# VectorE's small operations read one SBUF tile or PSUM, and the engines' orders are made anew, in a kernel of four graph layers

**Profile.** How to read it: one execution, slowest core, us unless ns; L and a number is a source line. 1 busy time by engine, 2 the same in 40 slices (tenths; PEclk the granted TensorE clock), 3 DMA queues, 4 the chain that set the end, 5 groups by cost and what they waited for, 6 DMA issues and landing times. The chain is left out here.

```text
span 259.0 us, 5460 instructions; the slowest of 8 cores (256.7 to 259.0 us)
## 1 busy us (share of the span) xinstructions
PE 239.6 (93%) x1890; PEld 205.7 (79%) x1890; DVE 215.4 (83%) x576; ACT 154.6 (60%) x323; POOL 120.2 (46%) x173
## 2 busy tenths in 40 slices
PE   6998899999999999999999999999979999989960
PEld 4677688899799889878978899879858898866850
DVE  0478989988999899997989987899996897987565
ACT  2284787485856966377556646766462657565550
POOL 1026355437508275450744262056672465782542
PEclk9999799999999999999999999999988999999996
DMA  5995310821003002000010010020100000101012
GB/s 134 296 274 169 84 43 4 239 48 59 4 23 82 0 0 63 1 20 4 13 51 0 3 41 24 0 65 0 41 3 0 32 11 3 41 1 43 1 41 81
DMA packets 10029, 13.20 MB, mean 51 GB/s; under 512 B 785, under 2 KB 8082, under 8 KB 9746
## 3 DMA queue, kind: packets, MB, share of 16 engines
q1 hardware_dynamic: 10002, 12.86, 17.1%
HBM read 10.76 MB, written 2.10 MB: 50 GB/s over the span
## 5 line engine op out<-in xcount | busy, mean ns | idle before, releaser
L598 POOL TENSOR_TENSOR var_eps<-mean_var,eps 128x2 f32<-128x2 f32 x31 | 7.3, 236 | 60.3 <-DVE mean_var L1122 60.2
L785 ACT ACTIVATE x<-res,shift,rstd 128x256 f32<-128x256 f32 x32 | 17.4, 594 | 15.4 <-DVE shift L1140 15.4
L1646 PE MATMUL psum<-wk_hi,xT_hi 128*128 128x258 f32 (+1 forms) x64 | 24.4, 381 | 0.5 <-DVE wts L1185 0.5
L602 POOL TENSOR_TENSOR rstd<-var_eps,minus_half 128x2 f32<-128x2 f32 x31 | 21.7, 698 | 2.4
L1646 PE MATMUL psum<-wk_lo,xT_hi 128*128 128x258 f32 (+1 forms) x64 | 22.1, 345 | 0.0
L1646 PE MATMUL psum<-wk_hi,xT_lo 128*128 128x258 f32 (+1 forms) x64 | 22.0, 343 | 0.0
L1140 DVE SCALAR_TENSOR_TENSOR shift<-mean_var,rstd 128x2 f32<-128x2 f32 x31 | 15.6, 505 | 7.0 <-POOL rstd L602 6.8
L1132 DVE TENSOR_TENSOR att<-psum,adjT 128x512 f32<-128x512 f32 x32 | 20.6, 679 | 0.4 <-PE psum L1713 0.3
L1646 PE MATMUL psum<-w_hi,zT_hi 128*128 128x256 f32 x64 | 19.0, 297 | 0.1
L1646 PE MATMUL psum<-w_hi,zT_lo 128*128 128x256 f32 x64 | 18.0, 282 | 0.0
L1646 PE MATMUL psum<-w_lo,zT_hi 128*128 128x256 f32 x64 | 18.0, 281 | 0.0
(11 more groups left out here) (210 smaller groups left out, 838.6 us busy)
## 6 DMA issues: line engine op xcount, KB each, us to landing
xt_in<-in_xt SPq DMA_DIRECT2D x8, 256.0 KB, 3.1
x<-in_x SPq DMA_DIRECT2D x8, 256.0 KB, 3.7
out<-wts SPq DMA_DIRECT2D x7, 256.0 KB, 2.2
vec<-in_v SPq DMA_DIRECT2D x3, 384.0 KB, 4.4
wts<-in_w SPq DMA_DIRECT2D x1, 1028.0 KB, 9.1
wts<-in_w SPq DMA_DIRECT2D x1, 1027.5 KB, 12.1
adjT<-in_adj_t SPq DMA_DIRECT2D x8, 128.0 KB, 5.9
adjN<-in_adj SPq DMA_DIRECT2D x8, 128.0 KB, 2.6
```

The lines of the kernel that those rows point to most:

```text
L598: pool.tensor_tensor(var_eps[k][:, :], mean_var[k][:, :, 1], (eps4 if k == 1 else eps)[:, :], ALU.add) \
L602: pool.tensor_tensor(rstd[k][:, :], var_eps[k][:, :], minus_half[:, :], ALU.pow) \
L785: act.activation(dst[:, g, :], res[k][:, g, :], ACT.Identity, scale=rstd[k][:, g:g + 1], bias=shift[k][:, g:g + 1]).then_inc(sem(f"x{k + 1 ...
L1646: last = pe.matmul(dst, a, r, start=b == 0 and j == 0, stop=b == len(lhs) - 1 and j == 2)
```

**Starting point.**

| what | value |
|---|---|
| median of 3 runs | 260.57 us (260.52 to 260.64) |
| the profiled execution: its time, its span | 260.77 us, 259.0 us |
| spans of the 8 cores | 256.7 to 259.0 us |
| TensorE matmul (PE) busy | 239.6 us (93%), 1890 instructions |
| VectorE (DVE) busy | 215.4 us (83%), 576 instructions |
| ScalarE (ACT) busy | 154.6 us (60%), 323 instructions |
| GpSimd (POOL) busy | 120.2 us (46%), 173 instructions |
| first matmul; matmuls after 252.0 us | 2.06 us; none |
| granted clock of TensorE, 26 to 52 us and 182 to 208 us | 0.93; in the other stretches of 26 us 1.00 |

**Reference program.**

```python
# layer 0: 8 heads of 32 features
Xp = X @ Wp + bp;  Xc = Xp @ C^T (by head)
out = relu(tanh(A * (Xc Xp^T)) Xp)
# layer 1: hypergraph convolution, twice, hidden size 512
prop(y) = Dn * (H (Be * (H^T y)))          # Dn, Be: inverse degrees, 0 where a degree is 0
out = prop(layernorm(relu(prop(x W1^T) + b1)) * gamma + beta) W2^T ... + b2 + x
# layer 2: attention with leaky relu, three hops
e = leaky_relu(sj + si + ab, 0.2);  T = A*exp(e) / rowsum(A*exp(e))
out = relu(X Wk0 + T X Wk1 + T T X Wk2 + biases)
# layer 3: gated, attention from sigmoid features
xg = x * sigmoid(deg*Wd + bd);  QK = sigmoid(xg Wqk^T + bqk)
s = (QK QK^T) * A;  out = relu((s/rowsum(s)) xg Wl^T + bl + xg Wr^T)
```

**Patch.** The shift becomes a product over three columns (mean, rstd, -1) of one tile `norm`, with stride 2. The degrees and the column for sj are read from PSUM instead of their copies in SBUF. Prelu and exp of layer 2 work in place in the PSUM bank of `si`, and alpha is taken from there. The sums that scale by row (hop2, mix) are written back to PSUM, and the relu with the residual reads them there. `ones_r`, the operand of the warm-up matmuls, is filled by VectorE itself. So the banks of si, hop2, prop, mix_0 (and y0 by another step) are emptied by another step:

```diff
-    "hop2": "hop2_read",          -    "y0_0": "y0_read_0",   -    "y0_1": "y0_read_1",
+    "hop2": "res2",               +    "y0_0": "sj",          +    "y0_1": "sj",
-    "mix_0": "mix_read_0",        -    "si": "e_pre",         -    "prop": "prop_read",
+    "mix_0": "res3_1",            +    "si": "alpha",         +    "prop": "node_r",
```

All planned times in `PLAN` and all banks in `BANK` are new. Warm-up matmuls go from 24 to 17. The 1 MB of weights `w_2` is loaded later (planned behind the third load of x transposed instead of ahead of it), and the loads of adjacencies are spread anew. A few lines of it:

```diff
-    "adj_loaded": [238, 322, 732, 948, 1647, 1689, 4069, 4111],
-    "once_w_2": [406],
+    "adj_loaded": [196, 280, 948, 2257, 2299, 5016, 5184, 8135],
+    "once_w_2": [906],
     "warm_up": [
-        0, 23, 46, 69, 413, 436, 588, 611, 634, 860, 883, 906, 1307, 21624, 21647, 21670, 22293, 22953, 22976,
-        22999, 23022, 23045, 23068, 23091],
+        0, 23, 46, 69, 92, 115, 862, 961, 984, 1007, 1100, 1123, 1146, 1528, 1551, 1574, 22249],
```

The code:

```diff
         x2, x3 = [sb("x2_0", [P, G, D]), sb("x2_1", [P, G, D])], [late2[:, 0, :, :], sb("x3_1", [P, G, D])]
         res = [sb("res0", [P, G, D]), sb("res1", [P, G, D]), late2[:, 1, :, :], late3[:, 1, :, :]]
         stats = [sb(f"stats{k}", [P, G, 6]) for k in range(LAYERS)]
-        mean_var = [sb(f"mean_var{k}", [P, G, 2]) for k in range(LAYERS)]
+        norm = sb("norm", [P, LAYERS, G, 6])
+        mean_var = [norm[:, k, :, 0:2] for k in range(LAYERS)]
         var_eps = [sb(f"var_eps{k}", [P, G]) for k in range(LAYERS)]
-        rstd = [sb(f"rstd{k}", [P, G]) for k in range(LAYERS)]
+        rstd = [norm[:, k, :, 2] for k in range(LAYERS)]
         shift = [sb(f"shift{k}", [P, G]) for k in range(LAYERS)]
 
         xT0_hi = [sb(f"xT0_hi{k}", [P, NC, G, P], F32R) for k in range(2)]
...
         y12 = sb("y12", [P, G, 2 * D + 1])
         y0 = sb("y0", [P, G, D + 2])
         sj = sb("sj", [P, G])
-        e_arg = late2[:, 2, :, 0:P]
-        e_exp = wts0[:, G * D:G * D + G * P].rearrange("p (g n) -> p g n", g=G)
         alpha = sb("alpha", [P, G, P])
         row_s, row_r = sb("row_s", [P, G]), sb("row_r", [P, G])
         hop1, xg = sb("hop1", [P, G, D]), sb("xg", [P, G, D])
 
         early = sb("early", [P, 3, NC, D])
         w2_f = early[:, 1:3, :, :].rearrange("p a c d -> p (a c) d")
-        gate, qk, mix = early[:, 0, :, :], early[:, 1, :, :], early[:, 2, :, :]
+        gate, qk = early[:, 0, :, :], early[:, 1, :, :]
         qk = qk.rearrange("p c (g n) -> p c g n", g=G)
         xg_hi, xg_lo = sb("xg_hi", [P, NC, G, P], F32R), sb("xg_lo", [P, NC, G, P], F32R)
         scores = sb("scores", [P, G, P])
...
                 pool.memset(ones[:, :], 1.0)
                 pool.memset(minus_half[:, :], -0.5)
                 pool.memset(eps[:, :], LN_EPS)
+                pool.memset(norm[:, :, :, 4:5], -1.0)
                 pool.memset(eps4[:, :], LN_EPS / 4)
                 pool.memset(y12[:, :, 2 * D:2 * D + 1], 1.0).then_inc(sem("consts"), 1)
                 pool.wait_ge(sem("consts"), 3)
...
 
 
             def e_pre_step(n, p):
-                if p == 0:
-                    act.wait_ge(sem("wk12_lo"), 1)
-                    act.wait_ge(sem("wk0_lo"), 1)
-                wait(act, "e_exp", p)
                 wait(act, "si", n)
                 wait(act, "sj", n)
                 for g in range(G):
-                    last = act.activation(e_arg[:, g, :], ps("si", p)[:, g * P:(g + 1) * P], ACT.Prelu,
-                                          bias=sj[:, g:g + 1], alpha=0.2)
+                    e_arg = ps("si", p)[:, g * P:(g + 1) * P]
+                    last = act.activation(e_arg, e_arg, ACT.Prelu, bias=sj[:, g:g + 1], alpha=0.2)
                 last.then_inc(sem("e_pre"), 1)
 
 
             def e_exp_step(n, p):
                 wait(act, "e_pre", n)
-                if p == 0:
-                    wait(act, "xcT", PLAIN_XC)
-                wait(act, "alpha", p)
-                act.activation(e_exp[:, :, :], e_arg[:, :, :], ACT.Exp).then_inc(sem("e_exp"), 1)
+                e_arg = ps("si", p)[:, 0:G * P]
+                act.activation(e_arg, e_arg, ACT.Exp).then_inc(sem("e_exp"), 1)
 
 
             def edge_w_step(n, p):
...
             def y0_read_0_step(n, p):
                 wait(act, "y0_0", n)
                 wait(act, "hop2_read", p)
-                wait(act, "sj", p)
                 wait(act, "si", p)
                 act.activation(y0[:, 0, :], ps("y0_0", p)[:, 0:D + 2], ACT.Copy).then_inc(sem("y0_read_0"), 1)
 
...
             def y0_read_1_step(n, p):
                 wait(act, "y0_1", n)
                 wait(act, "hop2_read", p)
-                wait(act, "sj", p)
                 wait(act, "si", p)
                 act.activation(y0[:, 1, :], ps("y0_1", p)[:, 0:D + 2], ACT.Copy).then_inc(sem("y0_read_1"), 1)
 
...
                 return t[:, :].unsqueeze(1).to_broadcast(shape)
 
             def degrees(p):
-                return prop[p][:, 0:G * (P + 1)].rearrange("p (g n) -> p g n", g=G)[:, :, P:P + 1]
+                return ps("prop", p)[:, 0:G * (P + 1)].rearrange("p (g n) -> p g n", g=G)[:, :, P:P + 1]
 
             def lo(dst, src, hi_part, name):
                 return dve.tensor_tensor(dst, src, hi_part, ALU.subtract).then_inc(sem(name), 1)
...
             def shift_of(k, n, p):
                 wait(dve, f"rstd{k}_1", n)
                 wait(dve, f"x{k + 1}_1", p)
-                dve.scalar_tensor_tensor(out=shift[k][:, :], in0=mean_var[k][:, :, 0], scalar=-1.0,
-                                         in1=rstd[k][:, :], op0=ALU.mult, op1=ALU.mult) \
-                    .then_inc(sem(f"shift{k}"), 1)
+                dve.tensor_reduce(shift[k][:, :], norm[:, k, :, 0:6:2], AX.X, ALU.mult).then_inc(sem(f"shift{k}"), 1)
 
             def read_y1(g, n, p):
                 wait(dve, f"y1_{g}", n)
...
                 if p == 0:
                     dve.wait_ge(sem("wk12_lo"), 1)
                 wait(dve, "hop2", n)
-                wait(dve, "x3_1", p)
                 wait(dve, "y0_bias", n)
                 for g in range(G):
-                    at = g
-                    last = dve.scalar_tensor_tensor(out=res[2][:, g, :], in0=ps("hop2", p)[:, g * D:(g + 1) * D],
-                                                    scalar=row_r[:, at:at + 1], in1=y0[:, g, 0:D],
+                    hop2 = ps("hop2", p)[:, g * D:(g + 1) * D]
+                    last = dve.scalar_tensor_tensor(out=hop2, in0=hop2, scalar=row_r[:, g:g + 1], in1=y0[:, g, 0:D],
                                                     op0=ALU.mult, op1=ALU.add)
                 last.then_inc(sem("hop2_read"), 1)
 
...
 
             def res2_step(n, p):
                 wait(dve, "hop2_read", n)
-                dve.scalar_tensor_tensor(out=res[2][:, :, :], in0=res[2][:, :, :], scalar=0.0, in1=x2[p % 2][:, :, :],
+                wait(dve, "x3_1", p)
+                dve.scalar_tensor_tensor(out=res[2][:, :, :], in0=ps("hop2", p).rearrange("p (g d) -> p g d", g=G),
+                                         scalar=0.0, in1=x2[p % 2][:, :, :],
                                          op0=ALU.max, op1=ALU.add).then_inc(sem("res2"), 1)
 
 
...
 
             def mix_read_0_step(n, p):
                 wait(dve, "attn_1", n)
-                wait(dve, "res3_1", p)
                 wait(dve, "r_bias", n)
                 for g in range(G):
-                    dve.scalar_tensor_tensor(out=mix[:, g, :], in0=ps(f"mix_{g}", p)[:, 0:D],
+                    dve.scalar_tensor_tensor(out=ps("mix_0", p)[:, g * D:(g + 1) * D], in0=ps(f"mix_{g}", p)[:, 0:D],
                                              scalar=att_r[:, g:g + 1], in1=rz3[:, g, 0:D],
                                              op0=ALU.mult, op1=ALU.add).then_inc(sem(f"mix_read_{g}"), 1)
 
...
                     dve.wait_ge(sem("wlr_lo"), 1)
                 wait(dve, "mix_read_1", n)
                 wait(dve, "x4_1", p)
-                dve.scalar_tensor_tensor(out=res[3][:, :, :], in0=mix[:, :, :], scalar=0.0, in1=x3[p % 2][:, :, :],
+                dve.scalar_tensor_tensor(out=res[3][:, :, :], in0=ps("mix_0", p).rearrange("p (g d) -> p g d", g=G),
+                                         scalar=0.0, in1=x3[p % 2][:, :, :],
                                          op0=ALU.max, op1=ALU.add).then_inc(sem("res3"), 2)
 
 
...
                     dve.wait_ge(sem("e_const"), 1)
                 wait(dve, "y0_read_1", n)
                 wait(dve, "e_pre", p)
-                dve.tensor_scalar(sj[:, :], y0[:, :, D], e_const[:, 0:1], None, ALU.add).then_inc(sem("sj"), 1)
+                for g in range(G):
+                    last = dve.tensor_scalar(sj[:, g:g + 1], ps(f"y0_{g}", p)[:, D:D + 1], e_const[:, 0:1], None, ALU.add)
+                last.then_inc(sem("sj"), 1)
 
 
             def zT_lo_0_step(n, p):
...
                 wait(dve, "e_exp", n)
                 wait(dve, "hop2", p)
                 wait(dve, f"adj{p % 2}_loaded", p // 2 + 1, 16)
-                dve.tensor_tensor(alpha[:, :, :], e_exp[:, :, :], adjT[p][:, :, :], ALU.mult) \
+                dve.tensor_tensor(alpha[:, :, :], ps("si", p)[:, 0:G * P].rearrange("p (g n) -> p g n", g=G),
```

(216 more changed lines are left out.)

**Estimate beforehand.** The prediction took TensorE to bound the kernel through the middle. With 3.3 us from its waits and 0.5 us from the tail, 260.6 - 3.8 = 256.8 us, range 252.8 to 260.8 us.

**Outcome.** New time over old: 0.9526, so faster.

The changed kernel takes 248.36 us (247.39 to 249.06, 4 runs), the kernel before beside it 260.61 us (260.52 to 260.85): a ratio of 0.9526, with a 95% interval of 0.9493 to 0.9559, 12.25 us faster.

A forecast was written before the change was run, and what follows sets the result against it.

The forecast's parts named there:

- what holds the shift, and how much of VectorE's time it takes: Shift on VectorE: long ones put down to GpSimd working on the same memory; without hold-ups 10.7 us of VectorE go.
- the total taken from VectorE: All changed VectorE operations together: 18 us of its 215.4 us go.
- alpha and the sums that are read in PSUM: VectorE's alpha and the sums from PSUM: an estimated 2 us less.
- sj: VectorE's sj: from 624 ns to two short ones of about 150 ns, 2.6 us less in all.
- node_r: VectorE's node_r: from 501 to about 160 ns, 2.7 us less in all.
- most of it is off the path: Most of the 18 us taken from VectorE was said not to move the kernel's end.
- the waits of TensorE that are named after x, xg and hop: TensorE's waits of 2.5, 1.5 and 1.2 us, with about 1.5 us smaller: 3.3 of 6.7 us given back.
- the order and the rest: New order, counted together with the shorter operations: 3.3 us of TensorE's waits given back.
- the earlier warm-up: First warm-up matmul, at the start: gives nothing by itself, as the first product waits for its weights.
- The tail: The last 7.1 us, in which no matmul runs: 0.5 us less.
- waits for banks held longer: Banks of si, hop2, prop, mix_0: if TensorE waits 1 us in most of eight pairs, 263 us; slower overall 0.17.

**Why the prediction was wrong.**

**The main cause.** The shift (minus the mean times rstd, 128x2), computed by VectorE from two operands in SBUF, was held up by GpSimd: 13 of 31 took 0.5 to 2.3 us instead of 0.16 us, each until a GpSimd instruction that had started earlier ended. Changed alone in the old order, to a product over three columns of one tile, it took the kernel from 260.76 to 251.97 us: 8.8 us, where the whole change gave 12.25 us. About 2 of the 8.8 us are TensorE's clock, which fell behind the longest of these hold-ups.

**Right: what holds the shift, and how much of VectorE's time it takes.** The prediction put the gap between a median of 160 ns and a mean of 505 ns down to GpSimd working on the same memory, and forecast 10.7 us less. With that shift changed alone VectorE's busy time fell from 215.4 to 205.5 us, by 9.9 us. With three of GpSimd's sums cut from 512 to 16 columns and VectorE left as it was, the long shifts fell from 13 to 8. The Trainium skill ("SBUF — State Buffer", section "Who interferes with whom") says that a VectorE instruction with two SBUF inputs contends with a GpSimd instruction that reads SBUF, while one with at most one SBUF input does not, outside the modes in which VectorE uses two ports, nor does a `tensor_reduce`; its section "Summary: rules for kernel authors" says that the second to issue blocks until the first has finished. The traces agree for the shift: none of the 31 new ones is over 161 ns, neither in the kernel after nor with the shift alone, where one starts 0.07 us into a GpSimd instruction of 2.39 us; and with both inputs in one tile the shift still took up to 1209 ns.

**A little too high: the total taken from VectorE.** 18 us were forecast, 15.3 us came. The shift fell by 11.0 us (15.6 to 4.6 us), alpha and the sums that are read in PSUM by 2.9 us, where 2 us were put. sj fell from 5.0 to 2.7 us (2.3 instead of 2.6 us) and node_r from 4.0 to 1.1 us (2.9 instead of 2.7 us), but in the new order another instruction with two SBUF operands, the product for inc_b, fell beside GpSimd: its mean rose from 414 to 672 ns, 2.1 us in all; some smaller groups rose too.

**Wrong: "most of it is off the path".** This step failed. It took the waits of TensorE that are named after x, xg and hop, with some smaller ones, 6.7 us, as all that the shorter operations could give back, and half of it as likely. The shift alone gave 8.8 us, of about 10 us that it took from VectorE. Two things are in it:

- A named wait holds only what ended it last. VectorE runs its instructions in order, so one that stands 1 us makes all behind it late, and TensorE meets the lateness in places that name another tile. With everything as in the kernel after but the shift in its old form, a shift at 53.67 us took 1.21 instead of 0.16 us, and TensorE stood 2.20 instead of 1.15 us for xpT_lo, which reads nothing of the shift and stands behind it on VectorE. With the shift alone changed, the same matmuls on a core without a lower clock led by 1.56 us at 27.6 us, 2.66 at 114.5, 3.77 at 129.8, 5.53 at 186.4 and 6.80 us at 229.1 us, where the idle time before the last was named after hop. TensorE's idle time fell there by 4.9 us (19.7 to 14.8 us) and the rest was in time that the page counts as busy (237.0 to 235.4 us). How much of the whole gain comes this way was not measured.
- The clock. In the kernel before, all eight cores had the 2.0 us wait behind the shift of 2.31 us, and on six of them a stretch at half the clock followed (3.4 us on the slowest core); these took 258.6 to 259.0 us, the two others 256.7 and 257.0 us. With the shift alone changed no core had it before its last matmul. That is about 2 of the 8.8 us, as the slowest core counts. The prediction had the row of the 2.0 us wait and counted its length alone.

**Too small: the order and the rest.** The new order with all old instructions gave 3.4 us (257.33 us), partly as it puts fewer shifts beside GpSimd (mean 351 ns). The other new forms gave 3.1 us more in that order (254.25 us), and the shift the last 5.9 us. With the shift's 8.8 us in the old order the parts come to 15.3 us where the whole is 12.25 us: the shifts' hold-ups beyond 160 ns are 10.8 us in the old order and only 6.6 us in the new one, so the order and the shift remove in part the same. The 5.9 us hold some of the clock as well: with the old shift in the new order it fell at 52 to 60 us on five of eight cores (251.2 to 253.6 us, the others 249.0 to 250.6 us), and in the kernel after on none there.

**Right, off the path:** the earlier warm-up. The first warm-up matmul starts at 1.04 instead of 2.06 us, but the first product of the loaded weights starts at 6.76 us, after a wait of 1.6 us for them, where it started at 6.35 us before. The tail gave 0.2 us, not the 0.5 us forecast: 8.0 us from the last matmul to the end before, 7.8 us after.

**Did not happen:** waits for banks held longer. None of TensorE's waits after is over 1.6 us, and that one is for weights.

**What to carry to other kernels.**

Look for small instructions whose mean is a multiple of their median, and for what GpSimd does at the long ones; where two SBUF inputs stand beside wide GpSimd work, give the instruction one input in SBUF, from a tile that holds all columns (a reduction along them), or take the other from PSUM. When two engines that both run in order are over 80% busy, as here, do not bound the gain by the waits that the profile names. Changing the shift's form took 9.9 us from VectorE and 8.8 us from the kernel in the old order, 6.5 and 5.9 us in the new one, and 5.7 and 4.9 us beside the narrow sums of GpSimd. In each of the three some of it is the clock: on cores on which it did not fall ahead of the last matmul, the medians of the spans differ by about 7, 4 and 3 us. So in this kernel a hold-up cost half to three quarters of its length, and more where the idle time behind it lowered the clock.
